# A graph layer's edge pass whose mixer advances four half steps per step in the first 14 steps

## The diff under test

The number of half steps per call site is taken from `beats(p)`: two in steps 0 to 13, one later, on all four engines that carry the mixer (TensorE, ScalarE, VectorE and SyncE, which loads and stores for it). With two call sites a step this is four half steps and then two. ScalarE's clearing of the sums, seven instructions of 128x1820 that stood ahead of the loop, goes into the loop, one at the start of each of the steps 3 to 9. The pieces themselves, their order on each engine and their waits stay as they are.

```diff
+MIX_RAMP = 14
+CLEAR_FIRST = 3
+def beats(p):
+    return 2 if p < MIX_RAMP else 1
@@ TensorE, step p
                 turn_scores(group_ready(p))
-            next(work, None)
+            for _ in range(beats(p)):
+                next(work, None)
             if p >= SUM_LAG:
                 scatter(p - SUM_LAG)
...
                 turn_weights(group_ready(p - 2))
-            next(work, None)
+            for _ in range(beats(p)):
+                next(work, None)
@@ ScalarE
-        for i in range(ACC_PARTS):
+
+        def clear_sums(i):
             lo_, hi_ = NT * AW * i // ACC_PARTS, NT * AW * (i + 1) // ACC_PARTS
             A.activation(acc[:, lo_:hi_], ones[:, 0:1].to_broadcast([P, hi_ - lo_]), ACT.Copy, scale=0.0).then_inc(acc_cleared, 1)
 
         for p in range(NPAIR + SUM_LAG):
             g, at_ = divmod(p, PG)
-            next(work, None)
+            if 0 <= p - CLEAR_FIRST < ACC_PARTS:
+                clear_sums(p - CLEAR_FIRST)
+            for _ in range(beats(p)):
+                next(work, None)
...
                 group_weights(group_ready(p - 2))
-            next(work, None)
+            for _ in range(beats(p)):
+                next(work, None)
@@ SyncE, step p
-            next(work, None)
-            next(work, None)
+            for _ in range(2 * beats(p)):
+                next(work, None)
```

## The program it belongs to

```python
xn = layernorm(x)
# gnn: typed attention over edges, softmax per destination node
score = sum(q_att[etype, dst] * k[src], -1) * pri[etype] / sqrt(64)
ex = exp(score - segment_max(score, dst)[dst])
agg = segment_sum((ex / segment_sum(ex, dst)[dst]) * v_msg[etype, src], dst)
gnn = sigmoid(skip)[ntype] * typed_matmul(agg, a_linears)
# mix: linear attention over the nodes, then a feed-forward part
Q = elu(xn @ Wq) + 1;  K = elu(xn @ Wk) + 1
msg = layernorm((Q @ KV) * Z * N @ Wm)
mix = xn + layernorm(relu(concat(xn, msg) @ W1) @ W2)
x = x + gnn + mix
x = x + ffn(layernorm(x))        # router, top half of the rows, gelu
```

## Where the time went without the edit

| | |
|---|---|
| time, median of 3 runs | 2150.52 us (2148.93 to 2153.29) |
| time of the profiled execution | 2152.64 us |
| its span | 2151.4 us |
| TensorE (PE) busy | 1901.1 us, 88% |
| VectorE (DVE) busy | 1667.4 us, 77% |
| ScalarE (ACT) busy | 1461.7 us, 68% |
| GpSimd (POOL) busy | 1196.4 us, 56% |
| HBM traffic | 583.73 MB, mean 271 GB/s |

### One profiled run, no edit

How to read it: one execution, slowest core, us unless ns; L and a number is a source line. 1 busy time by engine, 2 the same in 40 slices (tenths; PEclk the granted TensorE clock), 3 DMA queues, 4 the chain that set the end, 5 groups by cost and what they waited for, 6 DMA issues and landing times.

```text
span 2151.4 us, 37578 instructions
## 1 busy us (share of the span) xinstructions
PE 1901.1 (88%) x10412; PEld 1440.5 (67%) x10412; DVE 1667.4 (77%) x4105; ACT 1461.7 (68%) x4926; POOL 1196.4 (56%) x1207
## 2 busy tenths in 40 slices
PE   6999998998788999999999999999999973947999
PEld 5865555555567777777777777777777762634566
DVE  8856676655588999988999999999999985876511
ACT  7855555555367888887888888888888873733321
POOL 0033333433676777776777777777777721601565
PEclk9999999999799999999999999999999986977999
DMA  7957789899899999998989999899999936671321
GB/s 234 319 188 311 302 322 311 331 349 384 294 323 298 305 319 306 311 297 287 312 299 309 314 324 306 302 305 301 314 316 310 309 101 191 183 264 47 121 83 51
DMA packets 271463, 583.73 MB, mean 271 GB/s; under 512 B 45078, under 2 KB 185962, under 8 KB 264600
## 3 DMA queue, kind: packets, MB, share of 16 engines
q0 software_dynamic: 93936, 384.51, 51.5%
q1 hardware_dynamic: 177320, 196.82, 28.0%
HBM read 407.81 MB, written 176.99 MB: 272 GB/s over the span
## 4 chain that ended last, share of the span: by engine, by line
PE 55%; DVE 21%; issue 11%; POOL 4%; DMA 4%; DVEq 3%; ACT 2%; SPq 0%; POOLq 0%; ACTq 0%
PE bank L998 9%; PE bank L817 7%; PE bank L982 6%; PE bank L1188 4%; PE bank L796 4%; POOL arena L2479 4%; PE bank L1175 4%; PE bank L878 3%; PE bank L963 3%; DVE arena L2103 3%; DVE arena L2010 3%; DVE arena L2067 3%; PE bank L663 2%; PE bank L1140 2%; PE bank L707 2%
## 5 line engine op out<-in xcount | busy, mean ns | idle before, releaser
L2479 POOL DMA_INDIRECT arena<-table,arena x880 | 876.4, 996 | 326.7 <-issue 253.7
L1390 ACT ACTIVATE arena<-arena 128x64 f32<-128x64 f32 x3432 | 839.7, 340 | 0.0
L998 PE MATMUL bank<-arena 128*128 128x260 f32 x1760 | 439.3, 393 | 44.6 <-DVE arena L2103 43.8
L998 PEld LDWEIGHTS bank<-arena 128*128 128x128 f32 x1760 | 323.0, 192 | 121.7 <-issue 73.3
L2010 DVE TENSOR_TENSOR arena<-bank,arena 128x512 f32<-128x512 f32 x440 | 300.2, 685 | 72.2 <-PE bank L982 43.7
L982 PE MATMUL bank<-arena 128*128 128x256 bf16 x2640 | 336.3, 276 | 6.2 <-DVE arena L2010 6.2
L982 PEld LDWEIGHTS bank<-arena 128*128 128x128 bf16 x2640 | 259.1, 99 | 62.7 <-DVE arena L2010 7.0
L2020 DVE TENSOR_REDUCE arena<-arena 128x16 f32<-128x1024 f32 x220 | 268.0, 1218 | 20.7 <-DVE arena L2010 0.9
L817 PE MATMUL bank<-arena 64*128 64x512 f32 x832 | 208.0, 615 | 17.6 <-DVE arena L1755 12.5
L1272 ACT COPY arena<-bank 128x512 f32<-128x512 f32 x260 | 149.0, 596 | 81.7 <-PE bank L817 81.3
L2103 DVE TENSOR_TENSOR arena<-arena,bank 128x260 f32 x440 | 184.1, 418 | 10.2 <-PE bank L998 5.2
(11 more groups left out here) (329 smaller groups left out, 3006.1 us busy)
## 6 DMA issues: line engine op xcount, KB each, us to landing
arena<-q_parts SPq DMA_DIRECT2D x440, 192.0 KB
arena<-chunk_rel SPq DMA_DIRECT2D x220, 128.0 KB, 5.5
arena<-table,arena POOLq DMA_INDIRECT x880, 5.2
node_rows<-arena SPq DMA_DIRECT2D x24, 512.0 KB, 6.4
xl_and_sum<-arena SPq DMA_DIRECT2D x3, 3072.0 KB, 11.5
arena<-in_x SPq DMA_DIRECT2D x12, 512.0 KB, 7.6
xn<-arena SPq DMA_DIRECT2D x12, 512.0 KB, 7.8
xT<-arena SPq DMA_DIRECT2D x12, 512.0 KB, 8.1
```

The source lines that it names most:

```text
L998: ins = TE.matmul(bank[b][:, 0:AW], lhsT=so[p % 2][:, c % 2, j, :], rhs=values_of(c, j), start=j == 0, stop=j == HALF - 1)
L1390: ins = A.activation(seg, seg, ACT.Copy, scale=rows[:, C + h:C + h + 1])
L2479: G.indirect_dma_start(rows_of_pair(p, i % 2 * HALF + j), None, d_tab_rows[0:N * R, :], bass.IndirectOffsetOnAxis(ap=idxE[:, g, j, c:c + 1 ...
```

## Expected

Gathers were to pace the fill, TensorE closely followed by VectorE the later steps. Ending the mixer 14 steps sooner gains about 10 us (3 and 7), the fill pays 4: net 6 us less, 2145 us, range 2131 to 2159.

## Timing with the edit

The edit cost 0.75% of the run time.

The change made the kernel slower: 2166.97 us median (2156.66 to 2173.99) against 2150.78 us for the kernel before (2146.92 to 2156.41) in the same comparison, a ratio of 1.0075 with a 95% interval of 1.0056 to 1.0094. The profiled execution took 2169.76 us, with a span of 2168.6 us. The forecast was 2145 us, with a range up to 2159 us.

What follows compares the result with a forecast made beforehand.

Steps and rivals of the forecast that it cites:

- What paces the kernel before: GpSimd's gathers pace the fill at 5.0 us a step; later TensorE, closely followed by VectorE, at 5.4 us.
- The clears cost nothing: Clears moved from before the loop into ScalarE's idle time in the fill were to cost nothing.
- The steps that still gather at the end give 3 us: Eight late steps still expanding and scoring, held near 5.0 us by VectorE and gathers, give 0.4 us each.
- The drain gives 7 us: Last six steps: without the mixer, ScalarE's products and the adds bound a step at roughly 2.5 us, giving 7 us.
- The fill pays 4 us: First 14 steps: back-to-back mixer pieces make TensorE, ScalarE and VectorE wait for each other, 0.3 us a step.
- The other side: Fill: mixer's chain too slow, 6.3 us a step, 18 us lost for 10 won, 2159 us; slower by over 0.2%: 0.23.

## Review

### Why the prediction was wrong

The main cause: in the first 14 steps the kernel stopped being paced by GpSimd's gathers and became paced by one chain that runs through TensorE, ScalarE and VectorE, and these steps took 93.1 us instead of 72.5 us, 20.6 us more. The end of the pass gave back only 6.4 us. The time rose from 2150.78 to 2166.97 us.

- **What paces the kernel before.** That the gathers pace the fill at 5.0 us a step, and TensorE with VectorE the rest at 5.4 us, was right, with 5.2 us for the fill (72.5 over 14 steps; the prediction's own 0.99 and 0.30 us a gather give that too): before the change 65% of the chain in the fill lay on the gathers and 24% on issue, and the 195 steps between fill and end took 1066.1 us before, 5.5 us each, and 1067.9 us after. That TensorE has room in the fill was read from the emptiest 10 us of it, 4.91 us busy from 590 to 600 us; over the whole fill it was busy 57.95 of 72.5 us.
- **The clears cost nothing.** Right: with the clears alone spread over the loop and two half steps everywhere, the kernel took 2147.51 us against 2147.03 us for the kernel before (ratio 0.9999, 0.9989 to 1.0009), and with four half steps in the first 14 steps and the clears back ahead of the loop 2170.82 us, so the loss comes from the added half steps.
- **The steps that still gather at the end give 3 us.** Right in size and cause: the ten steps from 209 to 219 went from 53.5 to 50.3 us, 5.03 us each, and the gathers pace them after the change. With three half steps a step instead of four they took 54.4 us, no gain.
- **The drain gives 7 us.** It gave 3.2 us (43.5 to 40.3 us), and the mechanism missed as well. The prediction gave each of six draining steps 1.7 us of mixer on TensorE, and called TensorE full there from a row of 1740 to 1750 us, most of which lies before the last score at 1746.3 us. In the drain of the kernel before, TensorE was busy 33.1 of 43.5 us and had only 1.9 us of the mixer's matmuls in it; their last one started 3 us after the last score. The mixer did end 14 steps sooner, but on TensorE in step 205 instead of step 219, not 212 instead of 226. What fills the drain is the scatter, waiting for VectorE's adds. The size depends on the clock too: in four other kernels with four half steps in the first 14 steps (the clears put back; half of the mixer's matmuls left out in its first groups; ScalarE's and VectorE's pieces there cut short; both) the drain took 38.1 to 38.3 us at a granted clock of 0.96, against 40.3 us at 0.87.
- **The fill pays 4 us.** This is the step that failed, by 16.6 us. The prediction put 1.5 us of expansion and 3.4 us of mixer beside the 5.0 us of a step, found that it just fits, and took 0.3 us a step for waits, a number from no row. TensorE's work in the fill then equals the room without any rest, so that no wait and no slow clock can be absorbed; and 3.4 us is a figure of the steady part, at a granted clock of 1.00. Measured, a step has 5.61 us of busy TensorE (78.5 us over 14, at a granted clock of 0.90) and 1.04 us of idle (14.6 over 14), 6.65 us together. Of the idle time in the fill some 5 us were waits of TensorE for pieces of the mixer on the other engines before the change, and 13.1 us after it.
- **The other side.** The way named for a loss, the mixer's chain not keeping four half steps in 5 us with VectorE's products waiting behind it, 6.3 us a step and 2159 us, is what happened, and stronger: 6.65 us a step. VectorE's products waited 21.3 us for gathered rows in the fill before, and 20.5 us for TensorE's expansion after.

Three experiments show that it is the length of the chain, and not TensorE's load by itself. With all matmuls kept and only ScalarE's and VectorE's pieces of the mixer cut short in groups 1 to 3, the fill fell by 12.6 us, to 80.5 us, and the time was 2149.65 us against 2147.03 us for the kernel before. With half of the mixer's matmuls left out in groups 0 to 3, so that TensorE was busy 60.7 us in the fill, about as before the change (58.0 us), the fill was still 81.7 us long, 9.2 us more than before. Only both cuts together brought it near its old length, 74.4 us, and then the kernel was faster than before: 2143.77 us against 2150.70 us, ratio 0.9976 (0.9956 to 0.9996).

What stays open: how the 20.6 us divide between waits and clock, since fewer waits also raised the granted clock (0.97 against 0.90 in the run with short pieces); why three half steps in each of the 14 steps, half of the added work, still cost 8.1 us of fill (80.6 us, and 2155.27 us against 2150.70 us for the whole kernel); and why that kernel gained nothing from step 209 to 219. That the time is lost in single steps where a hand-over and the next expansion meet is a possible reading, and it wasn't isolated.

### What to carry to other kernels

Idle time of an engine is room for more of a chain only if the chain's own pieces aren't what it waits for: before moving interleaved work into a quiet stretch, add up one unit of it across all engines, with what else stands in those in-order streams, and compare that with the time it gets there. Here it was 26 to 33 us against 22.5 us. When the work of the busiest engine just fits the pace of the stretch, treat the stretch as one that this engine will pace, waits and slow clock included. Read the room from the whole stretch, not from its emptiest 10 us. Before pricing the end of a pipeline, look in the trace where each engine's last piece of the moved work stands: here TensorE's stood 3 us behind the last score, the steps ahead of it could only fall to the gathers' pace, and 28 half steps of about 0.85 us of TensorE each gave 6.4 us.

### What the runs showed of the hardware

The granted clock took a part that the forecast had left out. TensorE's matmuls of 128x256 float32 took 378 ns where the clock was at its higher level (2.4 GHz), while the mixer piece behind the longest hand-over of the chain shown above (L960) averaged more, in the fill after the change (busy us, mean ns, then idle):

```profile
L960 PE MATMUL bank<-arena 128*128 128x256 f32 x24 | 9.0, 542 | 1.8 <-ACT arena L1363 1.8
L943 PE MATMUL bank<-arena 128*128 128x256 f32 x24 | 5.7, 378 | 0.0
```

The eight of them at 587.90 us took 608 ns each; from 587.5 to 590.9 us the granted clock was 0.50, the lower level (1.2 GHz). With ScalarE's and VectorE's pieces of the mixer cut short, the same 24 instructions took 7.5 us, 468 ns each, and the fill's 421 recorded matmuls 71.9 instead of 78.5 us. In these two kernels a wait of the chain on ScalarE or VectorE was so paid twice, as idle time and as slower matmuls after it. The Trainium skill, page "TensorE: Matmul & The Clock Gate", section "What's actually happening", says that a gate sets the array's clock by how busy it has recently been; the traces agree, with a granted clock of 0.97 at 8.6 us of idle time and of 0.84 at 21.0 us in fills of about 81 us.
